# Mixture of experts on one core: GpSimd's weight split cut into 16 pieces, and one limit kept in a register

**Trace summary.** The page is one execution under the profiler, slowest core; times in us unless marked ns, Lnnn a source line. Parts: engine busy times, 40 slices in busy tenths (PEclk is TensorE's granted clock), DMA queues, the critical chain, the costliest instruction groups (busy, mean ns, idle before and its releaser), DMA issues. The chain is left out here.

```text
span 2169.2 us, 32000 instructions
## 1 busy us (share of the span) xinstructions
PE 1838.9 (85%) x10886; PEld 1494.4 (69%) x10887; DVE 1184.7 (55%) x2753; ACT 664.8 (31%) x1166; POOL 368.9 (17%) x312
## 2 busy tenths in 40 slices
PE   5888726889988895499999999838999999999996
PEld 4778616889888895355555555426778878878875
DVE  2666535665666656475767665523435445345353
ACT  2323212222222221245455453415222122132121
POOL 0033252220122201404030000001101011011010
PEclk9999957999999998599999999959999999999998
DMA  4112133221222212324343223234000000000000
GB/s 155 59 58 86 46 121 118 75 79 42 77 80 75 75 39 90 102 57 119 77 118 90 67 72 75 72 117 146 20 10 20 10 10 10 10 19 10 10 10 11
DMA packets 80399, 137.82 MB, mean 64 GB/s; under 512 B 10929, under 2 KB 60465, under 8 KB 78641
## 3 DMA queue, kind: packets, MB, share of 16 engines
q1 hardware_dynamic: 60768, 87.95, 14.0%
q0 software_dynamic: 9472, 38.97, 5.4%
q10 hardware_dynamic: 10064, 9.70, 1.3%
HBM read 84.68 MB, written 34.73 MB: 55 GB/s over the span
## 5 line engine op out<-in xcount | busy, mean ns | idle before, releaser
L1248 ACT ACTIVATE eh<-epsH,ebias 128x256 f32<-128x256 f32 x288 | 136.8, 475 | 409.2 <-PE epsH L1212 355.5
L192 PE MATMUL fmm<-fha,fh 128*128 128x512 f32 x1024 | 245.3, 399 | 12.0 <-ACT fh L287 6.5
L192 PE MATMUL fmm<-fhb,fh 128*128 128x512 f32 x1024 | 242.0, 396 | 1.7 <-ACT fh L287 1.7
L1947 DVE TENSOR_REDUCE mnmax<-mS 128x1 f32<-128x1024 f32 (+7 forms) x256 | 182.9, 753 | 102.8 <-PE mS L1641 99.4
L1775 ACT ACTIVATE mprob<-mST 128x512 f32<-128x512 f32 x288 | 169.1, 597 | 227.9 <-PE mST L1668 150.7
L192 PEld LDWEIGHTS fmm<-fha,fh 128*128 128x128 f32 x1024 | 192.7, 189 | 64.7 <-ACT fh L287 7.0
L192 PEld LDWEIGHTS fmm<-fhb,fh 128*128 128x128 f32 x1024 | 191.6, 188 | 48.1 <-ACT fh L287 2.2
L327 ACT ACTIVATE fg<-fmm,fscl 128x512 f32<-128x512 f32 x128 | 88.1, 688 | 385.9 <-PE fmm L192 385.9
L277 POOL TENSOR_TENSOR fha<-fg,fha 128x512 fp32r<-128x512 f32 x64 | 82.6, 1291 | 590.3 <-ACT fha L297 590.3
L1664 PE MATMUL mST<-mq_rows,mk_rows 128*128 128x256 f32 (+3 forms) x480 | 159.3, 386 | 17.2 <-DMA mq_rows<-mnmT_lo 15.1
L1273 DVE TENSOR_TENSOR eh_lo<-eh,eh_hi 128x256 fp32r<-128x256 f32 x288 | 157.2, 546 | 9.9
(11 more groups left out here) (280 smaller groups left out, 4014.7 us busy)
## 6 DMA issues: line engine op xcount, KB each, us to landing
first_expert<-expert_weights_dram POOLq DMA_DIRECT2D x8, 2048.0 KB, 8.1
mchecked<-ffn_weights_dram SPq DMA_DIRECT2D x32, 352.0 KB, 3.1
fstaged<-ffn_weights_dram SPq DMA_DIRECT2D x20, 512.0 KB, 4.0
ex<-slots_dram SPq DMA_DIRECT2D x37, 256.0 KB, 2.6
results_dram<-ey ACTq DMA_DIRECT2D x37, 256.0 KB, 2.1
mq_rows<-mq_hi SPq DMA_DIRECT2D x64, 128.0 KB, 2.4
axs<-xT_dram SPq DMA_DIRECT2D x4, 1024.0 KB, 7.0
axin<-x_dram SPq DMA_DIRECT2D x4, 1024.0 KB, 6.2
```

The costliest lines, as they stand in the source:

```text
L192: last = nc.tensor.matmul(ps, w, rhs[q][:, k, :], start=(k == 0 and q == 0), stop=(k == K - 1 and q == parts - 1))
L1248: nc.scalar.activation(h[:, m % 4], psH[m % 4][:], ACT.Relu, bias=bias[:, b, m:m + 1]).then_inc(h_act, 1)
L1947: nc.vector.tensor_reduce(nmax[n % 2][:, PLACE[i]:PLACE[i] + 1], s[:, :(i + 1) * P], X, ALU.max, negate=True).then_inc(s_free, 1)
```

**Starting point.**

| | us |
|---|---|
| median of three runs | 2170.16 |
| lowest, highest | 2167.59, 2180.71 |
| the profiled execution, its own time | 2170.88 |
| its span in the trace | 2169.2 |
| TensorE busy | 1838.9 (85%) |
| VectorE busy | 1184.7 (55%) |
| ScalarE busy | 664.8 (31%) |
| GpSimd busy | 368.9 (17%) |
| stage of the experts, in the trace | about 340 to 848 |

**Computes.**

```python
logits = flat_x @ W_router + b_router
top_vals, top_idx = jax.lax.top_k(logits, TOP_K)
...
for e in range(NUM_EXPERTS):
    expert_mask = jnp.any(top_idx == e, axis=-1)
    h = jax.nn.relu(flat_x @ W1[e] + b1[e])
    y = h @ W2[e] + b2[e]
    w = router_weights[:, e] * expert_mask.astype(x.dtype)
    final_output = final_output + y * w[:, None]
```

**Patch.** GpSimd's rounding of 4096 columns becomes 16 casts of 256 columns, and its subtraction becomes 16 subtractions of 256 columns. Only the last of each sixteen raises the semaphore. In the loop over experts, which is unrolled by two, the second expert of a pair takes its lower limit from the register that holds the first expert's upper limit, on every engine that walks the units.

```diff
@@ moe_phase
     MAX_UNITS = most_tokens // U
+    PIECE = 256
@@ for_units
                 for b in range(2):
                     e = 2 * pair + b
-                    before = eng.value_load(units[0:1, bass.ds(e + 1, 1)], min_val=0, max_val=MOST)
+                    before = upto if b else eng.value_load(units[0:1, bass.ds(e + 1, 1)], min_val=0, max_val=MOST)
                     upto = eng.value_load(units[0:1, bass.ds(e + 2, 1)], min_val=0, max_val=MOST)
@@ prepare, on GpSimd
                 wait_alone(pool, staged, 16 * e)
-                nc.gpsimd.tensor_copy(w_hi[b][:], stage[:]).then_inc(hi_done, 1)
+                for n in range(0, WN, PIECE):
+                    ins = nc.gpsimd.tensor_copy(w_hi[b][:, n:n + PIECE], stage[:, n:n + PIECE])
+                ins.then_inc(hi_done, 1)
                 pool.wait_ge(hi_done, PRIMED + e)
-                nc.gpsimd.tensor_tensor(w_lo[b][:], stage[:], w_hi[b][:], ALU.subtract).then_inc(lo_done, 1)
+                for n in range(0, WN, PIECE):
+                    ins = nc.gpsimd.tensor_tensor(w_lo[b][:, n:n + PIECE], stage[:, n:n + PIECE], w_hi[b][:, n:n + PIECE],
+                                                  ALU.subtract)
+                ins.then_inc(lo_done, 1)
```

**Forecast.** The prediction took TensorE to bound the expert stage. From 2170 us it took off 20 for the pieces and 1 for the kept limit, giving 2149 us, range 2132 to 2172.

**Outcome.** Run time went down by 0.92%.

| | before | after |
|---|---|---|
| median, us (8 runs each) | 2170.47 | 2149.59 |
| lowest to highest, us | 2167.38 to 2180.71 | 2145.65 to 2159.01 |
| ratio after to before, 95% interval | | 0.9908 [0.9885, 0.9932] |
| profiled execution, span, us | 2169.2 | 2154.3 |
| stage of the experts (first bias load to last result written by VectorE), us | 515.7 | 497.8 |

The kernel became 0.9% faster, 20.9 us by the medians. The two profiled executions lie 15.0 us apart in span; the stage of the experts is 17.9 us shorter and the parts around it a little longer. Of the 17.9 us, 10.9 are idle time of TensorE that is gone, and 7.0 are busy time: the same matmuls ran at a higher granted clock.

What follows compares the result with a forecast made beforehand.

Steps and rivals of the forecast that it cites:

- one VectorE operation passes for each piece: While GpSimd prepares weights, VectorE gets in between pieces; each of its sixteen short operations per unit may wait up to 0.7 us.
- the way to a slower kernel: GpSimd keeps SBUF between pieces, shutting VectorE out about 16 instead of 12.6 us, seven times: 2193 us; over 1% slower, chance 0.09.
- the size of what was open: Expert stage: 24.6 us of TensorE idle over seven waits plus some 18 us of lower granted clock, about 42 us.
- the pieces: GpSimd's weight preparation in pieces: 2 to 4.5 us back for each of seven experts, part of it clock, about 20 us.
- the last hidden tile: In the disturbed unit of 256 tokens, it comes about 4.5 us late, where it was about 6.5 us late before.
- the kept limit: One load fewer per engine at four of eight expert starts: 0.3 to 0.5 us each, under 2 us in all.
- GpSimd's own time: Per expert, sixteen subtractions take about 11.0 us instead of 8.9, about 16 us total; some 45 us spare, off the path.

**Why the total was right and two of its terms were not.**

**The main cause.** While one of GpSimd's 4096-column instructions ran, a VectorE instruction that read and wrote SBUF did not finish. Before, one GpSimd subtraction of 8.9 us held up VectorE's cast or subtraction of a hidden tile for 6.5 to 9.1 us, once for each of seven experts. TensorE waited 24.6 us for it in all, and its granted clock was 0.80 over the 26 us from the expert's start (six of the seven experts). In pieces of 256 columns VectorE gets in between: in the stage of the experts the waits fell by 7.9 us, the issue waits at the expert starts by 2.7 us, and the higher granted clock took 7.0 us off TensorE's busy time. With six of the seven splits all but left out the kernel took 36 us less than before; that is what this conflict cost. The pieces alone won 10.6 us of it, and pieces and kept limit together some 20, of which 2.7 are issue waits and not part of the conflict. So the change takes about half.

**Right: one VectorE operation passes for each piece.** The prediction held that short pieces let VectorE in, and gave as the way to a slower kernel that GpSimd might keep its access from piece to piece. It does not: beside 16 subtractions in a row VectorE's casts take 0.82 us and its subtractions 0.84, one for each piece of about 0.78 us. The Trainium skill, in "SBUF — State Buffer", section "SBUF: two separate sides", says that of a GpSimd instruction that reads SBUF and a VectorE instruction with two SBUF inputs the one that starts first has the shared ports for its whole instruction, and the other blocks fully. The trace agrees: the 9.08 us subtraction, which has two such inputs, ended just behind GpSimd's 8.91 us one.

**Right: the size of what was open.** The prediction put it at 42 us for seven experts: 24.6 us of waits and 18 of clock. (Its own 2.9 us of clock for each of seven experts make 20.) Six of seven would be 36 us, and 36 us were measured, in the trace 23.3 us of idle time and 12.9 of busy time. The clock is somewhat less of it than was reckoned.

**Mis-sized: the pieces.** The prediction took all seven experts alike, charged every VectorE operation with up to 0.7 us, whichever piece ran beside it, and expected 20 us from the pieces, 2 to 4.5 for each expert. With the pieces alone the kernel took 2162.75 us, ratio 0.9951 [0.9931, 0.9972], so they are worth 0.5%, about 10.6 us (6 to 15). A VectorE tile takes 0.66 us undisturbed, 0.94 us beside rounding pieces and 1.61 us beside subtraction pieces. The prediction had the last hidden tile 6.5 us late before and 4.5 us late after; measured at the sixth expert against 8.75 us in an undisturbed unit, it was 8.2 us late before, 3.9 with the pieces alone and 1.7 with both changes. So at that expert the pieces did more than was forecast. The forecast failed in that three of the seven won nothing. At the second, fifth and sixth expert and in the last stretch, the pieces alone shortened the stage by 5.7, 3.4, 2.8 and 4.2 us. At the first, third and fourth it grew by 1.9, 1.3 and 0.3 us: there GpSimd begins 2.0 to 4.1 us ahead of TensorE's first matmul, and its subtraction begins before one low tile is ready.

**Missing: the cut of the rounding decides whether the cut of the subtraction pays.** With only the subtraction in pieces the kernel took 2171.1 us, ratio 0.9999 [0.9987, 1.0011]; with only the rounding in pieces 2183.2 us, ratio 1.0037 [1.0023, 1.005]. The rounding in pieces puts the subtraction off by 2 to 3 us and fills that time with pieces that VectorE hardly feels, in which up to five of the eight tiles pass. If the rounding is whole, all eight run beside the subtraction: TensorE gets a tile every 1.60 us, stops and goes, waits 22.8 us in all and keeps a granted clock of 0.80 to 0.87. If the subtraction is whole, its 9 us hold falls a little later and TensorE waits 34.3 us.

**Mis-sized: the kept limit.** The prediction allowed under 2 us. Alone it gave a ratio of 0.9981 [0.9969, 0.9993], about 4 us (1.5 to 7), of which 2.7 us are seen as shorter issue waits in the trace of the changed kernel. Beside the pieces it looks worth more: both gave 0.9908 and, repeated, 0.9909 [0.9892, 0.9927], against 0.9951 for the pieces alone, some 9 us, by the intervals about 4 to 15. The traces place the surplus at the sixth expert: there TensorE starts the unit 0.6 us earlier against GpSimd, two more tiles pass beside the rounding (5 against 3), and the unit's output comes 14.0 in place of 17.8 us behind its first matmul. The sixth expert took 58.0 us before, 57.8 with the kept limit alone, 55.2 with the pieces alone, and 51.9 and 51.2 with both. At the second expert, where the limit is also kept, it added nothing to the pieces (64.1 and 63.6 us against 63.7). The forecast of 2149 us met 2149.59 by luck: this term was about as much too small as the pieces were too large. The gain of 0.9% also lies in "within 1%", to which the prediction gave a chance of 0.43, and not in "faster by over 1%", which it held likelier (0.48); the interval reaches over both.

**Mis-sized, without harm: GpSimd's own time.** The prediction had about 16 us for both parts, with 11.0 for the subtractions. They took 18.4 to 19.1 us, against 12.5: sixteen casts take 5.6 to 6.9 us in place of 3.6, sixteen subtractions 12.2 to 12.8 in place of 8.9. GpSimd then still waits over 30 us for the next expert, so nothing hangs on it.

**What stays open.** Whether both changes together gain more than the product of the two parts (0.9909 against 0.9932) is not shown by the times, whose intervals overlap. It rests on one expert of the traces, and tile counts differ by one between runs of like kernels; no run moved GpSimd's start against TensorE by itself. How the clock loss divides between the hold and the pause at the expert start is known only roughly: the clock was 0.80 with the hold and 0.87 to 0.93 nearly without GpSimd's work, and with both changes it was 1.00 at the sixth expert, where that pause was also shorter (2.0 us against 2.6).

**What to carry to other kernels.**

Where one engine's long instruction shuts another out, ask which short operations will stand beside which pieces, and price each kind by itself: here a tile cost 0.94 us beside one kind and 1.61 beside the other. Cutting one of two long instructions in a row can gain nothing or lose, since it also moves the other; run each cut alone before the gain is put down to one of them. A wait that is cut into many short ones is not gone while the consumer still gets its operands more slowly than it uses them. And look at every occurrence, not at one: where the blocking engine started 2 us or more ahead of the consumer, the pieces won nothing here.

**What the runs showed of the hardware.**

- Back-to-back GpSimd instructions without a wait between them let a waiting VectorE operation in each time: 0.82 and 0.84 us for operations that take 0.28 and 0.42 alone.
- VectorE operations beside 256-column float32 to float32r casts of GpSimd are slowed far less (mostly 0.3 to 0.5 us for a cast, 0.50 for a subtraction) than beside 256-column subtractions.
- A VectorE cast with its one input in SBUF is held by a long GpSimd subtraction as a VectorE subtraction is: 8.14 and 8.71 us for casts that take 0.28 alone.
- VectorE's casts from PSUM took 0.68 us beside GpSimd's subtraction pieces and without them.
- GpSimd pays for small pieces: 5.60 / 16 = 0.35 us or more for a cast of 256 columns against 3.61 / 16 = 0.23 in one long instruction, and 0.73 us or more for a subtraction against 8.91 / 16 = 0.56.
